# Batch 0's projection, residual and norms issued within batch 1's scan, and batch 1's routing weights turned later

## The edit

Batch 0's output projection, residual, norm, and its first two input projections for the next layer move from behind the scan into fixed places of units 38 to 61 of the same scan, on each engine's stream; in the last layer it is the final norm and the layer norm up to its rstd. The work of the step is the same. The square and rstd buffer `stat` moves from `dBu` to the rows of `tok` that hold the stored output, so pass 1 waits for pass 0's store before its first use. Between the last scan and the experts only batch 1's norms stay; weight parts are begun earlier, and each engine's order is interleaved anew. Batch 1's routing shares are computed at expert unit 6 and turned at unit 10, its weight splitting starts at unit 16 instead of 8, and two activation-table loads are added at unit 4.

```diff
 # TensorE, within the scan, after the sum of unit k
-                        if n == 4 and k // N + 1 < 2 * NC:
+                        if n == 2 and k // N + 1 < 2 * NC:
                             turn_du(k // N + 1)
+                        if k in (38, 40):
+                            if k == 38:
+                                pe.wait_ge(duT_kept, duT_number(p, l, 3) + 1)
+                            project_out(l, 0, (k - 38) // 2)
+                        if k == 46:
+                            pe.wait_ge(act_done, at(act_of, p, f"sq{l + 1}0" if l + 1 < NL else "sqf0"))
+                            average(0, stat[0], 0)
+                        if k == 53 and l + 1 < NL:
+                            pe.wait_ge(dve_done, at(dve_of, p, f"xn{l + 1}0"))
+                            project(l + 1, 0, 0, K + 1)
+                        if k == 57 and l + 1 < NL:
+                            pe.wait_ge(act_done, at(act_of, p, f"z{l + 1}0"))
+                            project(l + 1, 0, 0, K)
+                        if k == 53 and l + 1 == NL:
+                            pe.wait_ge(dve_done, at(dve_of, p, "x10"))
+                            centre(0, h[0])
+                        if k == 57 and l + 1 == NL:
+                            pe.wait_ge(act_done, at(act_of, p, "sqa0"))
+                            average(0, stat[0], 0)
...
                     scan(l)
-                    project_out(l)
+                    for c in range(NC):
+                        project_out(l, 1, c)
 # ScalarE, within the scan
+                            if k == 47:
+                                squares(0, h[0][:, :], f"h{l}")
+                            if k == 51:
+                                rstd_of(0, f"ms{l + 1}" if l + 1 < NL else "msf", f"ln{l + 1}" if l + 1 < NL else "lnf", 0)
+                            if k == 57 and l + 1 < NL:
+                                z_out(l + 1, 0, 0)
+                            if k == 57 and l + 1 == NL:
+                                act.wait_ge(pe_done, at(pe_of, p, "centred0"))
+                                act.activation(h[0][:, :], banks(0, 2), ACT.Copy).then_inc(act_done, 1)
+                                act.activation(stat[0], banks(0, 2), ACT.Square).then_inc(act_done, 1)
+                            if k == 61 and l + 1 < NL:
+                                zz_out(l + 1)
+                            if k == 61 and l + 1 == NL:
+                                rstd_of(0, "var", "lna", 0)
 # VectorE, within the scan
+                        if k == 44:
+                            residual(l, 0)
+                            if l + 1 < NL:
+                                edges()
+                        if k == 52 and l + 1 < NL:
+                            normalize(l + 1, 0)
+                        if k == 52 and l + 1 == NL:
+                            final_norm(0)
 # TensorE, ahead of the experts
+                logits(0, 0)
+                pe.wait_ge(act_done, at(act_of, p, "sqf1"))
+                average(1, stat[1])
+                pe.wait_ge(dve_done, at(dve_of, p, "x11"))
+                centre(1, h[1])
                 pe.wait_ge(parts_made, p * PARTS + 3)
+                pe.wait_ge(dve_done, at(dve_of, p, "lg0"))
+                gate_up(0)
+                pe.wait_ge(act_done, at(act_of, p, "sqa1"))
+                average(1, stat[1])
+                gate_up(1)
+                logits(1, 5)
...
+                    if i == 10:
+                        pe.wait_ge(dve_done, at(dve_of, p, "comb1"))
+                        turn_weights(1, range(TB // 2), 0)
+                        turn_weights(1, range(TB // 2, TB), 2)
+                        pe.wait_ge(act_done, at(act_of, p, "combT1"))
 # GpSimd, ahead of the experts
+                tokens_low(0)
                 weights_low("w1", 0)
                 weights_low("w3", 1)
-                for x_ in pair:
-                    pool.wait_ge(act_done, at(act_of, p, f"xhi{x_}"))
-                    lower(xlo[x_][:, :], h[x_][:, :], xhi[x_][:, :]).then_inc(parts_made, 1)
                 weights_low("w2", 2)
+                tokens_low(1)
 # VectorE, ahead of the experts
+                route(0, 0)
+                final_norm(1)
+                shares(0)
+                dve.wait_ge(act_done, at(act_of, p, "rstda1"))
+                nc.vector.tensor_tensor(h[1][:, :], banks(4, 2), stat[1], ALU.mult).then_inc(dve_done, 1)
+                route(1, 5)
```

More of the change, by code:

```diff
@@ L74, in act_layer @@
     def act_layer(l):
-        return (both(f"sq{l}") + both(f"ln{l}", f"rstd{l}") + both(f"z{l}") + of(0, f"zz{l}", f"conv{l}") + of(1, f"xs{l}")
+        first = (both(f"sq{l}") + both(f"ln{l}", f"rstd{l}") + both(f"z{l}") + of(0, f"zz{l}") if l == 0
+                 else of(1, f"sq{l}", f"ln{l}", f"rstd{l}", f"z{l}"))
+        ahead = (of(0, f"sq{l + 1}", f"ln{l + 1}", f"rstd{l + 1}", f"z{l + 1}", f"zz{l + 1}") if l + 1 < NL
+                 else of(0, "sqf", "lnf", "rstdf", "kept", "sqa", "lna", "rstda"))
@@ L76, in act_layer @@
+        return (first + of(0, f"conv{l}") + of(1, f"xs{l}")
                 + of(0, f"gate0{l}", f"gate1{l}") + of(1, f"conv{l}", f"gate0{l}", f"gate1{l}") + of(0, f"xs{l}") + of(1, f"xd{l}") + of(0, f"xd{l}")
                 + of(1, f"abs0{l}", f"abs1{l}", f"exp0{l}", f"log0{l}") + of(1, f"exp1{l}", f"log1{l}")
-                + of(0, f"abs0{l}", f"abs1{l}", f"exp0{l}", f"log0{l}", f"exp1{l}", f"log1{l}"))
+                + of(0, f"abs0{l}", f"abs1{l}", f"exp0{l}", f"log0{l}", f"exp1{l}", f"log1{l}") + ahead)
@@ L80, in dve_layer @@
     def dve_layer(l):
-        return (both(f"xn{l}") + of(0, f"edge0{l}", f"edge1{l}") + both(*[f"tap{k}{l}" for k in range(K)])
-                + of(0, *[f"zztap{k}{l}" for k in range(K)]) + of(1, f"relu0{l}", f"relu1{l}") + of(0, f"relu0{l}", f"relu1{l}")
+        edges = of(0, f"edge0{l}", f"edge1{l}")
+        first = both(f"xn{l}") + edges + both(*[f"tap{k}{l}" for k in range(K)]) if l == 0 else (
+            of(0, *[f"tap{k}{l}" for k in range(K)]) + of(1, f"xn{l}", *[f"tap{k}{l}" for k in range(K)]))
@@ L83, in dve_layer @@
+        ahead = of(0, f"h{l}") + (of(0, f"edge0{l + 1}", f"edge1{l + 1}") if l + 1 < NL else [])
+        later = of(0, f"xn{l + 1}") if l + 1 < NL else of(0, "normed", "x1")
+        return (first + of(0, *[f"zztap{k}{l}" for k in range(K)]) + of(1, f"relu0{l}", f"relu1{l}") + of(0, f"relu0{l}", f"relu1{l}")
                 + of(0, f"delta0{l}", f"du0{l}", f"delta1{l}", f"du1{l}")
-                + [f"gated{c}{l}{x}" for x in pair for c in range(NC)] + both(f"h{l}"))
+                + [f"gated0{l}0", f"gated1{l}0"] + ahead + [f"gated0{l}1"] + later + [f"gated1{l}1"]
+                + (of(0, "x2") if l + 1 == NL else []) + of(1, f"h{l}"))
@@ L86, in pe_layer @@
     def pe_layer(l):
-        return (both(f"ms{l}") + both(f"z{l}") + of(0, f"zz{l}") + of(1, f"xs{l}") + both(f"res0{l}", f"res1{l}")
+        first = both(f"ms{l}") + both(f"z{l}") + of(0, f"zz{l}") if l == 0 else of(1, f"ms{l}", f"z{l}")
+        ahead = of(0, f"ms{l + 1}", f"z{l + 1}", f"zz{l + 1}") if l + 1 < NL else of(0, "msf", "centred", "var")
+        return (first + of(1, f"xs{l}") + both(f"res0{l}", f"res1{l}")
                 + of(1, f"xp{l}") + of(0, f"xp{l}") + of(1, f"dt0{l}", f"dt1{l}") + of(0, f"dt0{l}", f"dt1{l}")
-                + both(f"out{l}"))
+                + of(0, f"out{l}") + ahead + of(1, f"out{l}"))
@@ L91, in program @@
+    routed = ["lg", "max0", "eq0", "cand0", "first0", "pick0", "left", "max1", "eq1", "cand1", "first1", "pick1", "dm"]
+    shared_out = ["rsum", "wt0", "wt1", "share0", "share1", "comb"]
     act_of = order(*both("xT"), *sum((act_layer(l) for l in layers), []),
-                   *both("sqf"), *both("lnf", "rstdf"), "w1hi", "w3hi", *both("sqa"), *both("lna", "rstda"), *both("xhi"), "w2hi", *both("rexp"), *both("combT"),
+                   "xhi0", "w1hi", "sqf1", "w3hi", "lnf1", "rstdf1", "w2hi", "rexp0", "sqa1", "lna1", "rstda1", "xhi1",
+                   "combT0", "rexp1", "turned1", "combT1",
@@ L93, in program @@
                    *both("sqb"), *both("lnb", "rstdb"), *both("o"))
     dve_of = order(*sum((dve_layer(l) for l in layers), []),
[L95 to L98, removed]
+                   *of(0, *routed), *of(1, "normed", "x1"), *of(0, *shared_out), *of(1, "x2"), *of(1, *routed),
@@ L99, in program @@
+                   *of(0, "whi", "wrest", "wmid", "wlo", "wparts"), *of(1, *shared_out), *of(1, "whi", "wrest", "wmid", "wlo", "wparts"),
                    *both(*[f"y{c}" for c in range(NC)]), *both("x4"))
     pe_of = order(*both("xT"), *sum((pe_layer(l) for l in layers), []),
-                  *both("msf"), *both("centred"), *both("var"), *both("logits"), *both("combT"), *both("centred2"), *both("var2"), *both("oT"))
+                  "logits0", "msf1", "centred1", "var1", "logits1", "combT0", "turned1", "combT1",
@@ L103, in program @@
```

(157 more changed lines are left out.)

36 lines of the change are left out of this document (19 added, 17 removed).

## The computation

```python
h = x                                            # [4, 1024, 128]
for i in range(2):                               # two Mamba layers
    xs, res = split(rmsnorm(h) @ Wi.T + bi)      # 256 + 256 channels
    xs = silu(depthwise_conv1d(xs, cw, cb))
    dlt, B, C = split(xs @ Wx.T)                 # 64, 16, 16
    delta = softplus(dlt @ Wdt.T + bdt)
    # scan over the 1024 tokens: s = exp(delta*A)*s + (delta*xs)*B ;  y = s . C + xs*D
    h = h + (y * silu(res)) @ Wo.T + bo
x = layernorm(x + rmsnorm(h))
shared = (silu(x @ sw1) * (x @ sw3)) @ sw2
logits = x @ router_w.T + experts_bias           # 8 experts, top 2, softmax of the two
moe = sum over experts of cw[e] * ((silu(x @ w1[e]) * (x @ w3[e])) @ w2[e])
out = layernorm(x + moe + shared)
```

## The kernel as it stood

| | |
|---|---|
| median of three runs | 1475.75 us (1473.25 to 1476.07) |
| profiled execution | 1472.93 us, span 1471.1 us |
| TensorE matmul busy | 1324.0 us, 90% |
| VectorE busy | 1129.1 us, 77% |
| ScalarE busy | 1024.8 us, 70% |
| GpSimd busy | 909.0 us, 62% |
| chain that ended last | TensorE 56%, GpSimd 24%, VectorE 8%, ScalarE 7% |
| granted TensorE clock, mean | 0.958 of full speed |

### Its profile

How to read it: one execution, slowest core, us unless ns; L and a number is a source line. 1 busy time by engine, 2 the same in 40 slices (tenths; PEclk the granted TensorE clock), 3 DMA queues, 4 the chain that set the end, 5 groups by cost and what they waited for, 6 DMA issues and landing times.

```text
span 1471.1 us, 16302 instructions
## 1 busy us (share of the span) xinstructions
PE 1324.0 (90%) x5376; PEld 817.8 (56%) x5376; DVE 1129.1 (77%) x1351; ACT 1024.8 (70%) x1784; POOL 909.0 (62%) x574
## 2 busy tenths in 40 slices
PE   5879999978999987999986999999599999789997
PEld 3345655435555536777632565553355555467774
DVE  3589999658999947856554999996599998487563
ACT  3678988467888854555466988875688986555554
POOL 1168888326889845565502888880388888545652
PEclk9989999988999997999998999999799999889998
DMA  5112222012232310000001232320133322000000
GB/s 157 33 50 87 97 90 94 15 33 58 89 96 88 94 36 0 1 1 0 1 29 32 83 90 94 94 72 0 32 86 94 93 87 72 0 1 1 1 1 29
DMA packets 52006, 77.60 MB, mean 53 GB/s; under 512 B 6257, under 2 KB 18514, under 8 KB 51922
## 3 DMA queue, kind: packets, MB, share of 16 engines
q1 hardware_dynamic: 51922, 76.56, 17.4%
HBM read 73.92 MB, written 2.62 MB: 52 GB/s over the span
## 4 chain that ended last, share of the span: by engine, by line
PE 56%; POOL 24%; DVE 8%; ACT 7%; issue 4%; SPq 0%; DMA 0%; POOLq 0%; DVEq 0%; ACTq 0%
POOL hs L429 22%; PE ps L866 19%; PE ps L757 14%; PE ps L709 7%; PE ps L774 3%; PE ps L811 2%; PE ps L789 2%; PE ps L692 2%; PE ps L742 2%; DVE hs L1054 2%; POOL last L425 2%; ACT dBu L464 1%; ACT dBu L466 1%; PE ps L858 1%; PE ps L672 1%
## 5 line engine op out<-in xcount | busy, mean ns | idle before, releaser
L429 POOL TENSOR_TENSOR hs<-hs,work 128x1024 f32<-128x1024 f32 x256 | 607.9, 2376 | 65.4 <-DVE hs L1054 56.6
L757 PE MATMUL ps<-hs,ident 128*128 128x512 f32 x1024 | 491.9, 605 | 15.4 <-POOL hs L429 15.3
L551 ACT ACTIVATE tok<-work,A_s 128x512 f32<-128x512 f32 x512 | 341.6, 714 | 76.5 <-DVE hs L1054 67.4
L540 ACT ACTIVATE dBu<-sp,BT 128x256 f32<-128x256 f32 x768 | 330.9, 494 | 36.0 <-DVE sp L1026 36.0
L709 PEld LDWEIGHTS ps<-ident,dBu 128*128 128x128 f32 x2048 | 239.9, 142 | 143.7 <-issue 115.9
L1054 DVE TENSOR_TENSOR_SCAN hs<-tok,ps 128x512 f32<-128x512 f32 x256 | 298.3, 1207 | 25.6 <-PE ps L709 17.5
L1054 DVE TENSOR_TENSOR_SCAN hs<-tok,last,ps 128x512 f32<-128x512 f32 x256 | 313.4, 1266 | 5.1 <-PE ps L709 4.6
L709 PE MATMUL ps<-ident,dBu 128*128 128x128 f32 x2048 | 268.2, 274 | 12.9 <-ACT dBu L540 11.3
L434 POOL TENSOR_TENSOR glo<-dBu,ghi 128x512 fp32r<-128x512 f32 x144 | 189.3, 1315 | 143.4 <-ACT ghi L607 143.4
L757 PEld LDWEIGHTS ps<-hs,ident 128*128 128x128 f32 x1024 | 177.1, 191 | 167.2 <-issue 134.5
L866 PE MATMUL ps<-xhi,w_parts 128*128 128x512 f32 x576 | 195.6, 421 | 2.5 <-ACT dBu L615 2.2
(11 more groups left out here) (146 smaller groups left out, 1249.6 us busy)
## 6 DMA issues: line engine op xcount, KB each, us to landing
work<-C_rows SPq DMA_DIRECT2D x256, 256.0 KB, 3.1
tok<-in_L_attn_x SPq DMA_DIRECT2D x4, 512.0 KB, 5.3
w_s<-in_L_ffn_w SPq DMA_DIRECT2D x2, 1024.0 KB, 9.0
out<-tok SPq DMA_DIRECT2D x4, 512.0 KB, 3.4
dBu<-in_L_attn_in_proj_w SPq DMA_DIRECT2D x1, 512.0 KB
C_rows<-hs SPq DMA_DIRECT2D x8, 64.0 KB, 1.9
w_s<-in_L_ffn_sw SPq DMA_DIRECT2D x3, 128.0 KB, 4.4
dBu<-in_L_attn_out_proj_w SPq DMA_DIRECT2D x1, 256.0 KB
```

The source lines that it names most:

```text
L429: nc.gpsimd.tensor_tensor(slot(hC, k), slot(hs, k), Cn[:, k % DEEP, :].unsqueeze(1).broadcast_to([P, HF, BANK]), ALU.mult).then_inc(hC_rea ...
L540: act.activation(dBu[:, k % DEEP, b * HF * P:(b + 1) * HF * P], duT[x_][c][:, b // 2, b % 2, :], ACT.Copy, scale=BT[:, x_, c * BLOCKS + b, ...
L551: act.activation(slot(dA, k)[:, f, :], delta[x_][:, f, c * BANK:(c + 1) * BANK], ACT.Exp, scale=A_s[:, l, f, n:n + 1]).then_inc(dA_ready, 1)
L757: ins = nc.tensor.matmul(ps[:, 2 + f, :], ident[:, :], slot(hC, k)[:, f, :], start=False, stop=n == N - 1)
```

## Expected

The prediction took TensorE and VectorE, both nearly full in the scans, as the bound. Scans +36, layer changes -6.6 and ways to the experts -12 gave +17, plus 1 for the store wait: 1493 us, range 1470 to 1509.

## On the chip

Run time went up by 3.2%.

The changed kernel takes 1522.86 us (1522.11 to 1524.72, four runs) against 1475.91 us (1473.25 to 1476.70) before: a ratio of 1.0323, with an interval of 1.0305 to 1.0341. It is 47 us slower, outside the predicted range.

The account below looks back on a forecast made before the run.

Parts of the forecast that it names:

- The scans: In the four scans: moved work costs 9 us each, 36 us in all, since TensorE and VectorE have no room.
- the floor within the 9: In each scan: 20 added TensorE passes take 8.7 us; with the idle filled, about 5 us more remains.
- What VectorE adds: In each scan: residual and norm on the full VectorE add something above the 5 us floor, making 9 us.
- The layer changes: At two layer changes: less work between stages saves 3.3 us each, 6.6 us in all.
- batch 1's chain: At a layer change: batch 1's projection, residual and norm stay there after batch 0's work leaves.
- The gains themselves: At a layer change: batch 0's projection saves some 2 us, zz's projection 1.8; VectorE's earlier convolution costs half a us.
- The way to the experts: Between last scan and experts: 6 us net saved in each of two passes, 12 us in all.
- The hold of the routing: Batch 0's routing: a small VectorE step waits out a GpSimd subtraction (5.01 us beside 5.09), possibly three times.
- The 53 us: Stretch ahead of the experts: could shrink by up to 13 us, since weight parts start some 15 us sooner.
- The wait on the store: A wait on the store adds 1 us to the forecast total.

## Looking back

### Why the prediction was wrong

The direction was right, and the size was not: 1493 us was forecast with at most 1509, and 1522.86 was measured. The prediction had three large terms, and all three missed to the same side, by 7.5, 5.0 and 19.4 us.

- **The scans, forecast at +9 us each (36), measured at 43.5 us together.** That TensorE has no room in a scan was right, and it is the main cause of the outcome: with 20 TensorE rows added to each scan of the old kernel, and with nothing waiting for them, it took 1503.5 us instead of 1475.3, 28.3 of the 47 us. The step that failed is the floor within the 9: TensorE's idle was to be filled and leave about 5 us of the rows' 8.7 to pay (with 5.0 us of idle in 178.8, the forecast's own rows give 3.7). The idle was not filled. It stayed at 4.8 to 5.1 us in a scan with the rows added, and they cost 7.6 us in each of the four scans, counted over the part of the scan that holds them (units 36 to 63 of 64).

  What VectorE adds was put at some 4 us in the 9, without a row for it; over that part the moved steps cost 3.4 us beyond the rows in a first layer's scan and 6.6 to 6.8 in a last layer's, 20.2 in all. Most of this, 12.7 us, is a hold: batch 0's norm took 3.39 us beside GpSimd's products instead of 1.22, and TensorE waited behind it. With the norm's second input read from PSUM instead of SBUF the changed kernel took 1510.3 us, 12.6 less. The prediction had seen just this hold, a 5.01 us step beside a 5.09 us GpSimd operation, and applied it to the routing only, although GpSimd is busy 87% of a scan (157.5 of 180.6 us). The other 7.5 us, with the residual, the norm at its normal length and ScalarE's steps in them, were not separated.

  Against this, units 4 to 35 took 90.9 us instead of 92.5 in every scan, 6.6 us in all that the forecast did not have. So the 36 came as near to 43.5 as it did partly by luck: without that gain the scans would have cost about 50 us.

- **The layer changes, forecast at -3.3 us each, measured at -0.7 and -0.9.** The step that failed is that batch 1's chain would run as fast without batch 0's beside it. Batch 0's rows had kept TensorE busy between batch 1's steps. Without them it idles 2.47 and 3.55 us, and the four rows behind each idle ran at half clock (granted clock 0.56 over either stretch), the lower of its two levels (1.2 of 2.4 GHz): 3.51 and 3.39 us, where four such rows take 1.89 at full clock. That is 3.1 us, above the whole difference between forecast and result. The gains themselves came: batch 1's projection ended 7.1 us after the scan's last product instead of 8.9, and batch 0's second input projection was gone. In the stretch from the scan's last product to the low-rank projections the granted clock fell from 1.00 to 0.90 of full speed. The Trainium skill, TensorE: Matmul & The Clock Gate, section "The HAM clock gate", states that the clock follows how busy the engine has been of late. The trace agrees with this rule (0.90 with these gaps; 1.00 before, where the longest gap between these steps was 1.37 us). No run filled the gaps, so this part rests on the two traces.

- **The way to the experts, forecast at -6 us each, measured at +3.5 and +3.9.** This is the largest miss, 19 us. The hold of the routing was forecast as a risk that would leave a gain; it came in full, three steps of 4.7 to 5.1 us beside 15 us of weight parts, and batch 1's centring waited 14.7 us for them. The 53 us that the forecast started from also reach 15 us past the first expert product (to 575.3 us, against 560.4), over the turning of both batches' weights, of which the change moves batch 1's behind the tenth unit. In pass 0 the first expert product still came sooner after the scan (31.4 us instead of 35.8). Most of that was gone when the fifth expert unit's products began (54.0 against 54.9 us), and from there to the last expert row it took 155.3 us instead of 150.9, 4.4 more. All of the 4.4 lies before the eleventh unit (17.4 us for six units instead of 12.9), where the trace has batch 1's two table loads, shares and turning between the products; this is read from the trace, and no run moved them back. Delaying the weight parts until the routing was done cut the routing from 17.2 to 3.1 us, made each way 1.6 and 1.9 us shorter and left the kernel at 1521.9 us: the steps behind the routing were then held beside the same 15 us of weight parts, and TensorE waited for the parts themselves. So two engines share that stretch in turns, and beginning the one sooner delays the other.

The wait on the store, forecast at 1 us, lies in the change of pass, which grew by 1.4 us. That is no measure of it: with the TensorE rows alone, and no such wait, the same stretch grew by 3.4 us.

### What to carry to other kernels

Before work is moved into a loop, take each engine's idle inside that loop: where the busiest engine has next to none, the work pays nearly its full time there (here 7.6 of 8.6 us), and only what was on the path that it left comes back. VectorE steps with two SBUF inputs are best kept out of stretches that GpSimd fills, or given one input in PSUM: here such a step cost the rest of the GpSimd operation on top of its own time (3.39 us instead of 1.22). Work that seems to be waiting in a latency chain may be what keeps TensorE's clock up for the rows that are on the path.

### What the runs showed that was not expected

- Taking rows away can slow the rows that stay: with 56 rows instead of 77, the layer change up to the low-rank projections took 35.3 us, only 0.6 less than before, at a granted clock of 0.90 instead of 1.00.
- One hold can cost more than its own length: in the last layer's scan TensorE waited 2.83 us behind the held norm and then ran at half clock, and the hold cost 4.1 to 4.3 us there, against 2.2 in the first layer's scan, where the clock stayed up.
- Scans of one kernel differ at their start: the first four units took 10.3 us where their sums ran at full clock and 12.0 where four sums ran at half. This made the rows alone look as if they cost 5.9 us in one scan and 8.8 in another.
- A hold moves with the order: the same 15 us of GpSimd's weight parts fell on three routing steps (14.8 us) or, begun later, on three steps of the shares (4.79 us for one, 10.04 for two).
